# W1 of two row blocks inside the attention, W1 results by way of DRAM, and gelus queued one step ahead

**Profile.** The page is one execution under the profiler, slowest core; times in us unless marked ns, Lnnn a source line. Parts: engine busy times, 40 slices in busy tenths (PEclk is TensorE's granted clock), DMA queues, the critical chain, the costliest instruction groups (busy, mean ns, idle before and its releaser), DMA issues.

```text
span 2301.5 us, 50584 instructions; the slowest of 8 cores (2287.4 to 2301.5 us)
## 1 busy us (share of the span) xinstructions
PE 2128.0 (92%) x19344; PEld 975.8 (42%) x19344; DVE 1266.6 (55%) x2152; ACT 1560.1 (68%) x1607; POOL 85.9 (4%) x114
## 2 busy tenths in 40 slices
PE   3789999999999999998798778999999999999989
PEld 1334444444444444444344333444444444444433
DVE  3334444332223232324464898777778777777772
ACT  3389999999999999998696333444444444444440
POOL 0100000001000000002000000000000000000000
PEclk9889999999999999999899999999999999999999
DMA  7163345426122221119744555333333333333321
GB/s 183 21 110 78 47 77 95 61 43 96 28 32 33 33 27 19 22 39 203 191 140 132 180 172 165 102 121 128 117 129 128 128 128 129 128 128 119 111 96 65
DMA packets 198970, 229.30 MB, mean 100 GB/s; under 512 B 126672, under 2 KB 130768, under 8 KB 198736
## 3 DMA queue, kind: packets, MB, share of 16 engines
q1 hardware_dynamic: 120720, 189.31, 25.5%
q0 software_dynamic: 78016, 36.76, 13.1%
HBM read 211.38 MB, written 54.53 MB: 116 GB/s over the span
## 4 chain that ended last, share of the span: by engine, by line
PE 57%; DVE 20%; issue 8%; DMA 7%; ACT 7%; DVEq 1%; SPq 0%; POOL 0%; ACTq 0%; POOLq 0%
PE pO L716 13%; PE pS L697 13%; PE pF L603 8%; PE pO L744 8%; PE pS L733 6%; PE pF L617 5%; DVE g L973 4%; DVE nf L975 4%; DVE g L970 4%; ACT PT L1072 4%; ACT g L1089 3%; DMA w1s<-w1d 2%; PE pF L632 2%; DVE nf L961 1%; DMA wv<-wqkv 1%
## 5 line engine op out<-in xcount | busy, mean ns | idle before, releaser
L1072 ACT ACTIVATE PT<-pS,gb 128x1024 bf16<-128x1024 f32 x1024 | 1068.7, 1122 | 66.2 <-PE pS L697 63.6
L733 PE MATMUL pS<-xn,w1s 128*128 128x512 bf16 x2048 | 782.0, 383 | 23.5 <-DMA w1s<-w1d 21.2
L744 PE MATMUL pO<-w2b,gbuf 128*128 128x512 bf16 x2048 | 736.0, 381 | 8.0 <-DVE gbuf L987 6.7
L716 PE MATMUL pO<-vt,PT 128*128 128x65 bf16 x8192 | 432.9, 195 | 1.2 <-ACT PT L1072 0.8
L1088 ACT ACTIVATE g<-nf 128x1024 f32<-128x1024 int16 x128 | 135.3, 1057 | 429.4 <-DVE nf L961 429.3
L697 PE MATMUL pS<-qp,kp 64*128 64x256 bf16 x4096 | 404.5, 276 | 10.6 <-ACT PT L1072 8.9
L716 PEld LDWEIGHTS pO<-vt,PT 128*128 128x128 bf16 x8192 | 309.0, 98 | 219.0 <-issue 218.9
L603 PE MATMUL pF<-xn,wqk 128*128 128x512 bf16 x1024 | 320.5, 380 | 14.7 <-DMA wqk<-wqkv 12.6
L733 PEld LDWEIGHTS pS<-xn,w1s 128*128 128x128 bf16 x2048 | 201.9, 99 | 272.1 <-issue 43.9
L744 PEld LDWEIGHTS pO<-w2b,gbuf 128*128 128x128 bf16 x2048 | 201.0, 98 | 247.8 <-issue 14.4
L697 PEld LDWEIGHTS pS<-qp,kp 64*128 64x128 bf16 x4096 | 118.5, 94 | 355.1 <-issue 351.2
(11 more groups left out here) (93 smaller groups left out, 1222.9 us busy)
## 6 DMA issues: line engine op xcount, KB each, us to landing
w1s<-w1d SPq DMA_DIRECT2D x256, 256.0 KB, 4.6
xin<-x1s SPq DMA_DIRECT2D x61, 512.0 KB, 4.7
xin<-x SPq DMA_DIRECT2D x37, 512.0 KB, 4.9
out<-xin SPq DMA_DIRECT2D x32, 512.0 KB, 3.0
x1s<-xin SPq DMA_DIRECT2D x25, 512.0 KB, 3.3
xext<-x SPq DMA_DIRECT2D x16, 512.0 KB, 8.3
wqk<-wqkv POOLq DMA_DIRECT2D x32, 256.0 KB, 7.1
attd<-att SPq DMA_DIRECT2D x128, 64.0 KB, 1.9
```

Source lines behind the costliest of these rows:

```text
L716: ins = engine.matmul(pO[:, t % 2, (qt * 2 + h) * 65:(qt * 2 + h + 1) * 65], PT[:, n % 4, at:at + 128], vt[nb][:, kt, (head + h) * 65:(hea ...
L733: ins = engine.matmul(pS[:, k % 2, h * 512:(h + 1) * 512], w1s[:, i % 5, dc, :], xn2[:, b % 2, dc, :], start=(dc == 0), stop=(dc == NDC - 1))
L744: ins = engine.matmul(pO[:, plan.bank[unit], :], gbuf[b % 2][:, hm, tt * 128:(tt + 1) * 128], w2b[:, hm, nb * 512:(nb + 1) * 512], start=( ...
L1072: engine.activation(PT[:, n % 4, :], pS[:, n % 2, :], AF.Exp, bias=gb[:, g:g + 1], scale=SCALE).then_inc(sem["exp_a"], 1)
```

**Timings so far.**

| | us |
|---|---|
| median of 3 runs (lowest, highest) | 2309.52 (2308.45, 2429.36) |
| profiled execution: time, span of its slowest core | 2303.0, 2301.5 |
| TensorE busy in the span | 2128.0 (92%) |
| VectorE busy | 1266.6 (55%) |
| ScalarE busy | 1560.1 (68%) |
| attention exps, first start to last start | 110.8 to 1244.6 |

**Computes.**

```python
# x [16, 2048, 1024]; 16 heads of 64; ff = 4096
x = x + attention(layernorm(x)) @ w_proj + b_proj
h = layernorm(x) @ w1 + b1                 # [.., 4096]
h = round(h * 256) / 256
g = interp(h, 33 points of the exact gelu on [-4, 4])   # 0 below, identity above
g = round(g * 256) / 256
x = x + round((g @ w2 + b2) * 256) / 256
```

**Modification.** W1 of row blocks 0 and 1 (64 tiles, 512 matmuls) becomes filler in the second half of the attention, in the banks of pF; VectorE instead of ScalarE evacuates those tiles. W1 tiles of blocks 2 to 7 (192) stay in the feed-forward part, but 60 of them are laid into its first 16 steps and the rest over steps 16 to 121. Each W1 result of every block (128x512, int16) is stored to a DRAM buffer `n16d` and loaded again two steps before its use. In step k the gelus of step k+1 are queued ahead of the interpolation of step k, and the int16-to-bf16 cast into `gbuf` moves from VectorE to ScalarE (`rounded`). Feed-forward steps are 144. The loads of W2 are issued in every second attention step from about step 950, where before they were issued in every sixth, the remainder in feed-forward steps. One row buffer of the projection's ring and one of `t32` are dropped to make room.

```diff
 NST = NB * NHP
...
+class Weave:
+
+
+
+    def __init__(self, plan, rows):
+        self.plan = plan
+        self.rows = [[list(tasks), marks, 0] for tasks, marks in rows]
+        self.at = 0
+
+    def short(self, row, t):
+        tasks, marks, done = row
+        if not tasks:
+            return 0
+        if t >= marks[-1][0]:
+            return 1 << 30
+        for (t0, u0), (t1, u1) in zip(marks, marks[1:]):
+            if t0 <= t < t1:
+                return u0 + -(-(u1 - u0) * (t + 1 - t0) // (t1 - t0)) - done
+        return 0
+
+    def step(self, t):
+        while True:
+            if not self.plan.open_tiles:
+                self.at = max(range(len(self.rows)), key=lambda i: self.short(self.rows[i], t))
+            row = self.rows[self.at]
+            if self.short(row, t) <= 0:
+                return
+            try:
+                got = next(row[0][0])
+                row[2] += 1
+                yield from got
+            except StopIteration:
+                row[0].pop(0)
+
...
+    def w1_task(self, b, ring, n):
+
+        while b not in self.ln2_done:
             yield []
-
-    def ffn_start(self):
-        self.at(16, ("w1first",))
+        for hm in range(NHM):
+            unit = ("w1", b * NHM + hm)
+            self.open_bank(unit, ring)
+            for dc in range(NDC - 1):
+                yield [("w1m", unit, dc)]
+            self.close_bank(unit, ring)
+            items = [("w1m", unit, NDC - 1), unit]
+            if hm == NHM - 1 and b + 2 < NB:
+                self.at(2, ("ln2", b + 2))
+            yield items
+
+    def w1_first(self):
+        yield [("w1load", i) for i in range(5)]
+
+    def w2_first(self):
...
         self.w2n = 0
         for n in range(NG * PAIR):
             if n == 6 * PAIR:
-                self.xext_users = [u for k, u in self.xring.free if k >= 4]
-                self.xring.free = [(k, u) for k, u in self.xring.free if k < 4]
+                self.xext_users = [u for k, u in self.xring.free if k >= 3]
+                self.xring.free = [(k, u) for k, u in self.xring.free if k < 3]
             if n == 8 * PAIR:
-                self.lanes.append(Lane(n, NG * PAIR - 8, [
-                    (qk(9), 64), (v(1, 1, range(0, 4)), 32), (qk(10), 64), (v(1, 1, range(4, 8)), 32),
-                    (qk(11), 64), (v(1, 1, range(8, 12)), 32), (qk(12), 64), (v(1, 1, range(12, 16)), 32),
-                    (qk(13), 64), (qk(14), 64), (self.proj_ahead(0, 2), 5), (self.pause(24), 24), (qk(15), 64),
-                    (self.ffn_start(), 1), (self.proj_task(0, 2, self.fbank), 272)]))
-            if n == 14 * PAIR + 16:
-                self.lanes.append(Lane(n, NG * PAIR - 4, [(self.ln2_task(0, self.xring), 12),
-                                                          (self.ln2_task(1, self.xring), 12)]))
+                attention = [qk(9), qk(10), v(1, 1, range(0, 4)), qk(11), v(1, 1, range(4, 16)), qk(12), qk(13), qk(14),
+                             qk(15), self.w2_first()]
+                others = [self.proj_ahead(0, 2), self.proj_task(0, 2, self.fbank), self.w1_first()]
+                others += [self.w1_task(b, self.fbank, n) for b in range(NEARLY)]
+                self.lanes.append(Weave(self, [
+                    (attention, [(n, 0), (n + 56, 64), (n + 118, 128), (n + 182, 224), (n + 246, 384), (n + 438, 577)]),
+                    (others, [(n + 6, 0), (n + 246, 300), (NG * PAIR - 4, 278 + 1 + NEARLY * 256)])]))
             yield n
 
...
         if n == PAIR:
             pre.append(("b1",))
-        if self.over and n % 6 == 0 and self.w2n < NHM:
+        if self.over and n % 2 == 0 and self.w2n < NHM:
             pre.append(("w2load", self.w2n))
             self.w2n += 1
         for item in self.tick():
-            self.over = self.over or item[0] == "w1first"
-            pre.append(item)
+            if item[0] == "ln2":
+                self.lanes.append(Lane(n, n + 24, [(self.ln2_task(item[1], self.xring), 12)]))
+            else:
+                pre.append(item)
...
-        proj1 = Lane(0, NHP * 16, [(self.proj_task(1, 2, self.obank), 272)])
-        self.proj1 = proj1
-        for k in range(NST + 18):
+        self.sbank = Slots(range(4))
+        tiles = [self.w1_task(b, self.sbank, 0) for b in range(NEARLY, NB)]
+        n = (NB - NEARLY) * NHM * NDC
+        first = 60 * NDC
+        self.ffn_lanes = [
+            Rate(tiles, [(0, 0), (NHP, first), (NST - 6, n)]),
+            Rate([self.proj_task(1, 2, self.obank)], [(0, 0), (NHP - 1, 272)]),
+        ]
+        self.lanes = [lane for lane in self.lanes if isinstance(lane, Lane) and lane.tasks]
+        for lane in self.lanes:
+            lane.lo, lane.hi, lane.units, lane.done = 0, 3, lane.units - lane.done, 0
+        for k in range(NST + NHP):
             yield k
 
     def ffn_step(self, k):
-        b, hp = divmod(k, NHP)
-        hh = k - NHP - 1
-        pre, fill, post = [], [], []
-        gens = []
+        pre, fill = [], []
+        if k == 0:
+            pre += [("n16load", 0), ("n16load", 1), ("parts", 0)]
+        if k + 2 < NST:
+            pre.append(("n16load", k + 2))
+        if k + 1 < NST:
+            pre.append(("parts", k + 1))
         if k < NST:
-            gens.append(self.w1_unit(k))
-        if 0 <= hh < 16 * NB:
-            gens.append(self.w2_half(*divmod(hh, 16)))
-        if hp == 0 and 0 < b < NB - 1:
-            self.lanes.append(Lane(k, k + NHP - 1, [(self.ln2_task(b + 1, self.lring), 12)]))
-        if k < NHP:
-            for _ in range(2):
-                if self.w2n < NHM:
-                    pre.append(("w2load", self.w2n))
-                    self.w2n += 1
-        if k == 5:
+            pre.append(("act", k))
+        for item in self.tick():
+            if item[0] == "ln2":
+                self.ln2_wait.append(item[1])
+            else:
+                pre.append(item)
+        while self.ln2_wait and self.ln2_wait[0] in self.x1_done:
+            self.lanes.append(Lane(k, k + 5, [(self.ln2_task(self.ln2_wait.pop(0), self.xring), 12)]))
+        while self.w2n < NHM:
+            pre.append(("w2load", self.w2n))
+            self.w2n += 1
+        if k == NHP:
             pre.append(("b2",))
         for lane in self.lanes:
             pre += lane.step(k)
-        n = 0
-        while gens:
-            left = []
-            for gen in gens:
-                items = next(gen, None)
-                if items is not None:
-                    fill += items
-                    left.append(gen)
-            gens = left
-            if b == 0 and n < 16:
-                fill += self.proj1.step(hp * 16 + n)
-                n += 1
+        w2 = self.w2_half(*divmod(k - NHP, 16)) if k >= NHP else iter(())
+        todo = [[(i + 0.5) / 16, w2] for i in range(16)] if k >= NHP else []
+        for lane in self.ffn_lanes:
+            m = lane.units(k)
+            todo += [[(i + 0.5) / m, lane.items] for i in range(m)]
+        for _, items in sorted(todo, key=lambda x: x[0]):
+            fill += next(items, [])
         if k == NHP - 1:
-            keep = [(i, u) for i, u in self.xring.free if i < 3]
-            self.xmore_user = [u for i, u in self.xring.free if i == 3][0]
-            self.lring.free, self.pring.free = keep[:1], keep[1:]
-        if k == NST:
-            post = [("gelu", NST - 1), ("act", NST - 1)]
-        return pre, fill, post
+            fill += list(self.ffn_lanes[1].rest())
+        return pre, fill, []
...
+class Rate:
+
+
+    def __init__(self, tasks, marks):
+        self.items = itertools.chain(*tasks)
+        self.marks = marks
+        self.done = 0
+
+    def units(self, k):
+        for (k0, u0), (k1, u1) in zip(self.marks, self.marks[1:]):
+            if k0 <= k < k1:
+                n = u0 + -(-(u1 - u0) * (k + 1 - k0) // (k1 - k0)) - self.done
+                self.done += n
+                return n
+        return 0
+
+    def rest(self):
+        for items in self.items:
+            yield from items
 
 
...
-                b, hp = divmod(k, NHP)
-                i = 2 * k + h
+            def w1_matmul(unit, dc):
+                i = unit[1]
+                b = i // NHM
                 if dc == 0:
                     e.wait_ge(sem[f"w1in{i % 5}"], 16 * (i // 5 + 1))
                     e.wait_ge(sem["tr2_v"], 4 * b + 4)
-                    if k < 2:
+                    if b >= NEARLY:
                         e.wait_ge(sem["exp_a"], N_EXP)
-                    else:
-                        e.wait_ge(sem["n16_a"], 2 * (k - 2) + 2)
-                ins = engine.matmul(pS[:, k % 2, h * 512:(h + 1) * 512], w1s[:, i % 5, dc, :], xn2[:, b % 2, dc, :],
+                    bank_free(unit)
+                bank = pF[:, plan.bank[unit], :] if b < NEARLY else pSb[:, plan.bank[unit], :]
+                ins = engine.matmul(bank, w1s[:, i % 5, dc, :], xn2[:, b % 2, dc, :],
                                     start=(dc == 0), stop=(dc == NDC - 1))
...
```

(140 more changed lines are left out.)

77 lines of the change are left out of this document (37 added, 40 removed), and 2 rows, old and new, of the table SEMS.

**Estimate beforehand.** TensorE was taken to bound the attention's second half and the later feed-forward steps, VectorE the first 16. Terms: 2309 + 98 + 10 - 90 - 4 = about 2323 us, set at 2315, range 2240 to 2350.

**After the run.** Slower: a run takes 5.7% more time than it did.

The changed kernel is slower: the ratio to the kernel before is 1.0572, 95% interval 1.0457 to 1.0688. Timed again on another chip it took 2428.9 us, the kernel before 2303.6 us: ratio 1.0541 (1.0525 to 1.0558), 125 us more. Some executions are slower because the cores of one die, or of both, show a lower clock, so every time from here on is the median of the others. The experiments ran on three chips, on which the kernel before took 2303.7, 2303.6 and 2301.8 us, so that their times can be compared.

A forecast was written before the change was run, and what follows sets the result against it.

The forecast's parts named there:

- TensorE bounds the attention, so the 512 matmuls cost 110 us there: Second half of the attention: TensorE always busy from 680 to 760 us, so moved matmuls add 512 x 0.214 = 110 us.
- Idle time of TensorE takes 12 us off that, attention +98: Second half of the attention: TensorE's idle time, chiefly 21 us between 1060 and 1160 us, absorbs perhaps 12 us; attention +98.
- The first 16 feed-forward steps take 11 us each, +10: First 16 feed-forward steps: VectorE-paced at 10.3 us before; then 47 instead of 32 large matmuls, 11 us a step, +10.
- The later steps take 6.4 us, -90: Next 112 feed-forward steps: from 7.2 us, paced by TensorE, to 6.4 us with a new loop over the cast, -90.
- The DRAM round trip is prefetched two steps and should hide: Feed-forward part: storing W1 results to DRAM and reloading them two steps ahead should cost no time; no term in the sum.
- The loop over the cast: Later feed-forward steps: split of step k+1 overwrites what step k-1's cast on ScalarE reads, after three 1.23 us interpolation operations.
- The end is one step shorter, -4, and the start may lose some of its gap: Feed-forward part: the end, W2 alone, loses one step, -4 us; the start may lose some gap, no size given.
- The forecast's way to end faster, steps at TensorE's 5.8 us,: Later feed-forward steps: VectorE's additions fill the wait for the cast, 112 steps run at 5.8 us, another 67 off, about 2250.

The follow-up runs named there:

- all four edits: Changed kernel with row work spread and behind the matmuls, filler paced by both rows' sum, reloads on GpSimd's queue, interpolation result written over n16: 2290.5 us, ratio 0.9947.

**Why the prediction was wrong.**

The forecast was 2315 us, 0.2% more than before; the changed kernel takes 2428.9 us against 2303.6 (5.4% more). The main cause is that the moved matmuls were paid in full in the attention, and that the part behind it could not cash in their absence: there TensorE idled for other engines instead. The 512 matmuls put 110 us on TensorE's path in the attention; behind it the time fell by 5 us. In the feed-forward steps behind the 16th, TensorE's busy time fell from 780 to 657 us, but its idle time rose from 25 to 113. Four edits that change no arithmetic, three to the order and waits there and one to the filler in the attention, brought the part behind down by 119 us and the kernel to 2290.5 us.

- **"TensorE bounds the attention, so the 512 matmuls cost 110 us there": right.** With W1 of one block instead of two the last exp came 55.1 us earlier, 0.215 us a matmul, against the 0.214 reckoned.
- **"Idle time of TensorE takes 12 us off that, attention +98": wrong by 32 us.** The attention grew by 130 us, and idle time took nothing off: in the second half TensorE idled 31 us before and 37 us after. Of the 20 us lost besides the matmuls, 14 are bunching: while a tile of one filler row is open the other row falls behind, and then it lays up to 16 matmuls in one step. Pacing by the sum of both moved the last exp from 1375.0 to 1361.4 us (means of four kernels each). The other 6 us stay open.
- **"The first 16 feed-forward steps take 11 us each, +10": wrong.** From step 0 to 16 they took 205 us, 12.8 each, where they had taken 166: +39. The 11 us are TensorE's work alone: it was busy 172 us there (134 before). Its 33 us of idle time were as long as before and came on top. Several steps of 13 to 22 us stand among steps of 10, but with the row work spread and put behind the matmuls the 16 steps still took 198 us.
- **"The later steps take 6.4 us, -90": wrong in the mean, and the mechanism named was only part of it.** The loop was rightly seen: split, interpolation, cast on ScalarE, and an undisturbed step is 6.06 us, even less than 6.4. But the mean from step 16 to 127 is 6.94 us, so 111 steps gained 36 us and not 90. Two couplings were overlooked. The first: the change squeezes the second normalization's rows from 15 steps into 5 and leaves their transposes ahead of each step's matmuls. Once TensorE is no longer the slowest, it reaches them early and waits there for ScalarE and VectorE, 104 us in all from the last exp on and 70 us in these steps, where it had waited 1.0 us. It then runs at half clock (0.43 us a matmul), while VectorE waits for its output tiles, 38.5 us in these steps where it had not waited before. Spreading those rows and putting them behind the matmuls, nothing else, took 56 us off the kernel.
- **"The DRAM round trip is prefetched two steps and should hide": wrong, and the second coupling.** VectorE waited 51 us for it. The reload stands in SyncE's queue behind stores of W1 results that wait for ScalarE; issued by GpSimd, the wait was 2.2 us and the kernel 28 us faster.
- **The loop over the cast** cost 46 us once rows and reloads were partly mended (rest of the span 995.7 to 950.0 us). It was removed by writing the interpolation's result over a buffer that is free, so that no split waits for the cast.
- **"The end is one step shorter, -4, and the start may lose some of its gap": right in direction.** From the start of the last step's interpolation to the end it took 2 us less, from the last exp to step 0 it took 6 us less. So the sum forecast 14 us more than before and 125 were measured: 32 of the missing 111 lie in the attention, 29 in the first 16 steps, 54 in the later ones and 2 at the end, less 6 at the start.
- **The forecast's way to end faster, steps at TensorE's 5.8 us,** came near the step of the kernel without these couplings, 5.94 us in the mean with all four edits. It got there without the loop over the cast; in the changed kernel the additions that were to fill the wait for the cast left 38.0 us of it.

The granted clock added to the cost of the waits. Its mean was 0.979 on the slowest core before and 0.958 in the repeat of the changed kernel. With two levels, 2.4 and 1.2 GHz, the share of time at the lower one is twice what lacks to 1: 97 us before, 204 us after. With all four edits the mean was 0.978 again. The Trainium skill, "TensorE: Matmul & The Clock Gate", section "HAM oscillation — how this bites in real kernels", describes the pattern for waits on DMA, after which each burst of matmuls starts cold; this trace agrees for waits on ScalarE, with 0.43 us a matmul behind a wait of 4.6 us and 0.22 us in the steady stretches.

The move of the cast took 427 ns a step off VectorE and put 1,045 ns on ScalarE, in a loop with VectorE; no run puts it back, so what it gained or cost by itself is not shown. The Trainium skill, "Trainium Architecture — The Big Picture", section "The five engines, in one table", puts simple arithmetic up to about 3 times faster per element on VectorE; here it was 2.4 times.

What stays open: 6 us of the attention's growth; what of the first 16 steps could be won back, where ScalarE also waited 27.5 us for stores of W1 results to DRAM, which no run removed; and why matmuls put back behind the attention cost nearly as much there (44 us for 256) in the changed kernel. TensorE's busy time rose by 61 us and its idle time fell by 18; that the engines take turns in held steps is argued from the chain of waits and was not isolated.

**What to carry to other kernels.**

Moving work off an engine pays only where that engine stays the slowest; read the next slowest loop before counting the gain. Look also for instructions of the relieved engine that wait for others: with fixed orders on all engines, a wait that was hidden while it lagged (1.0 us here) can become the pacer (104 us) once it leads. Put such instructions behind the independent work of their step and leave steps between producer and consumer. Reckon a stage as the engine's work and its idle time, and give a reason before letting the idle time vanish. A prefetch is only as early as the waits ahead of it in its queue, and filler shared by two sources is better paced by their sum (14 us here).

**What the runs showed of the hardware.**

- One wait of TensorE of 4.6 us was followed by matmuls of 128x512 at 0.43 us each instead of 0.22; the clock cost thus came on top of the wait, with VectorE idle 7.3 us behind both.
- A reload of 256 KB from DRAM landed 3.8 us after its issue in the median of the first changed profile. The reloads that lie on its chain of waits from 1700 to 1900 us, at a DMA share of 0.45, took 3.7 to 6.5 us, up to about a whole step.
